# A GRU step whose fp32 product of reset gate and old state is computed on GpSimd

### Which function is being tuned?

```python
def step(H, xs):
    xz, xr, xh = xs
    Z = jax.nn.sigmoid(xz + H @ Whz.T + bhz)
    R = jax.nn.sigmoid(xr + H @ Whr.T + bhr)
    H_tilda = jnp.tanh(xh + R * H @ Whh.T + bhh)      # (R * H) @ Whh.T
    H_new = Z * H + (1.0 - Z) * H_tilda
    Y = H_new @ Whq.T + bhq
    return (H_new, Y)
_, Ys = jax.lax.scan(step, h0, (Xz, Xr, Xh))          # 128 steps, H: 16 x 128
```

### What does the change do?

The fp32 product `rh` of reset gate and old state is taken out of VectorE's program and put into GpSimd's, which now runs through the same ticks and waits in each GRU step for the reset gate (`g_rs`). VectorE keeps the fp16 product `rh_hi` and, before it computes the remainder, waits for its own `rh_hi` and for GpSimd's `rh`.

```diff
@@ gpsimd
             pool.tensor_tensor(b_s[:, 2, :, :], b_r1[:, :, :], b_s[:, 1, :, :], ALU.subtract).then_inc(split_b, 1)
+            pool.wait_ge(split_b, 5)
+
+            def tick(k, par, rnn, front, scan, gru, y_, ffn, pair):
+                c3, odd = k - 3, 1 - par
+                if gru:
+                    for j in range(CT):
+                        n = CT * c3 + j
+                        start = isinstance(c3, int) and c3 == 0 and j == 0
+                        before = cond[:, :] if start else hg[:, odd, j - 1, :] if j else hg[:, par, CT - 1, :]
+                        pool.wait_ge(g_rs, n + 1)
+                        pool.tensor_tensor(rh[:, :], g_r[:, :], before, ALU.mult).then_inc(g_rh, 1)
+
+            run_ticks(pool, tick)
@@ vector
                         dve.wait_ge(g_rs, n + 1)
                         dve.tensor_tensor(rh_hi[:, :], g_r[:, :], before, ALU.mult).then_inc(g_rh16, 1)
-                        dve.tensor_tensor(rh[:, :], g_r[:, :], before, ALU.mult).then_inc(g_rh, 1)
...
                     if gru:
+                        dve.wait_ge(g_rh16, n + 1)
                         dve.wait_ge(g_rh, n + 1)
                         dve.tensor_tensor(rh_lo[:, :], rh[:, :], rh_hi[:, :], ALU.subtract).then_inc(g_rlo, 1)
```

### Where does the old version spend its time?

The page is one execution under the profiler, slowest core; times in us unless marked ns, Lnnn a source line. Parts: engine busy times, 40 slices in busy tenths (PEclk is TensorE's granted clock), DMA queues, the critical chain, the costliest instruction groups (busy, mean ns, idle before and its releaser), DMA issues.

```text
span 520.8 us, 14295 instructions
## 1 busy us (share of the span) xinstructions
PE 446.7 (86%) x4868; PEld 332.3 (64%) x4868; DVE 360.8 (69%) x2082; ACT 281.7 (54%) x1332; POOL 10.7 (2%) x21
## 2 busy tenths in 40 slices
PE   4489899999898998688899999998998998997765
PEld 1177787778765555477667667667767767765532
DVE  3967656665842266888878878888888788777451
ACT  2354555555433556555765665765665765643534
POOL 2500000000000000000000000000000000000000
PEclk9979999999999999555555555555555555555556
DMA  7200000000000000000000000000000000000000
GB/s 247 50 2 3 1 0 0 0 0 1 1 2 2 0 1 2 2 2 1 3 2 8 4 2 11 0 0 10 0 0 10 0 0 13 1 2 11 2 1 20
DMA packets 6237, 5.43 MB, mean 10 GB/s; under 512 B 2514, under 2 KB 5268, under 8 KB 6196
## 3 DMA queue, kind: packets, MB, share of 16 engines
q1 hardware_dynamic: 5476, 4.57, 2.9%
q10 hardware_dynamic: 720, 0.34, 0.2%
HBM read 3.86 MB, written 1.05 MB: 9 GB/s over the span
## 4 chain that ended last, share of the span: by engine, by line
PE 67%; DVE 21%; ACT 6%; issue 4%; DMA 1%; DVEq 0%; ACTq 0%
PE psum L594 7%; PE psum L565 6%; PE psum L556 5%; PE psum L583 4%; PE psum L444 4%; PE psum L423 4%; PE psum L486 3%; PE psum L562 2%; PE psum L546 2%; PE psum L566 2%; PE psum L479 2%; PE psum L630 2%; PE psum L681 2%; PE psum L352 2%; PE psum L403 2%
## 5 line engine op out<-in xcount | busy, mean ns | idle before, releaser
L807 ACT ACTIVATE g_r<-psum 128x16 f32<-128x16 f32 x128 | 23.5, 184 | 77.1 <-PE psum L566 76.3
L562 PEld LDWEIGHTS psum<-hg_hi,w_lo 128*128 128x128 f16 x254 | 26.7, 105 | 57.3 <-DVE hg_hi L1308 52.0
L562 PE MATMUL psum<-hg_hi,w_lo 128*128 128x16 f16 x254 | 45.3, 189 | 20.3 <-DVE hg_hi L1308 19.2
L1250 DVE TENSOR_TENSOR rh_hi<-g_r,hg 128x16 f16<-128x16 f32 x127 | 22.2, 174 | 36.0 <-ACT g_r L807 32.5
L827 ACT ACTIVATE g_ht<-psum 128x16 f32<-128x16 f32 x128 | 23.6, 184 | 39.6 <-PE psum L566 37.4
L594 PE MATMUL psum<-relu,w_d 128*64 128x256 f32 x128 | 43.5, 658 | 1.2 <-ACT relu L868 1.2
L563 PE MATMUL psum<-hg_hi,w_hi 128*128 128x16 f16 x254 | 41.5, 174 | 0.0
L816 ACT ACTIVATE h_rnn<-psum,b_rnn 128x16 f32<-128x16 f32 x128 | 35.7, 279 | 10.6 <-PE psum L566 10.2
L565 PE MATMUL psum<-hg_lo,w_lo 128*128 128x16 f16 x254 | 37.7, 182 | 3.1
L724 ACT ACTIVATE kbd<-psum,kmask 128x128 f32<-128x128 f32 x128 | 36.8, 390 | 0.0
L711 ACT ACTIVATE xx<-psum 128x256 f32<-128x256 f32 x42 | 16.3, 388 | 37.5 <-PE psum L353 37.5
(11 more groups left out here) (219 smaller groups left out, 1413.6 us busy)
## 6 DMA issues: line engine op xcount, KB each, us to landing
x_all<-in_x SPq DMA_DIRECT2D x4, 256.0 KB, 5.8
out_t<-x_all SPq DMA_DIRECT2D x8, 128.0 KB, 1.9
w_ff<-in_w_ff SPq DMA_DIRECT2D x1, 512.0 KB, 5.8
rep_f<-in_rep SPq DMA_DIRECT2D x1, 512.0 KB, 6.2
w_rec<-in_w_rec SPq DMA_DIRECT2D x1, 256.0 KB, 6.5
c_w<-in_c_w ACTq DMA_DIRECT2D x1, 192.0 KB, 5.0
w_qkv<-in_w_qkv SPq DMA_DIRECT2D x1, 192.0 KB, 5.0
w_gx<-in_w_gx SPq DMA_DIRECT2D x1, 192.0 KB
```

Source lines behind the costliest of these rows:

```text
L562: pe.matmul(ps, w_lo[:, w, :], hi, start=False, stop=False, skip_group_check=True)
```

### How fast was the old version?

| | before |
|---|---|
| time, median of 3 runs | 521.99 us (521.56, 521.99, 526.97) |
| span of the profiled execution | 520.8 us |
| TensorE (PE) busy | 446.7 us, 86% |
| VectorE (DVE) busy | 360.8 us, 69%, 2082 instructions |
| ScalarE (ACT) busy | 281.7 us, 54% |
| GpSimd (POOL) busy | 10.7 us, 2%, 21 instructions |
| chain that ended last | PE 67%, DVE 21%, ACT 6%, issue 4% |
| mean granted clock of TensorE | 0.697 of full speed |

### Did it help?

Run time went up by 1.3%.

The kernel with the change takes 529.07 us (median of 4 runs, 527.45 to 535.14), the kernel before in the same comparison 524.48 us (4 runs, 521.56 to 527.04). The ratio is 1.0129, with a 95% interval of 1.0079 to 1.0179: slower by about 1.3%.

A forecast was written before the change was run, and what follows sets the result against it. The prediction took the change to act on the GRU's recurrence, where TensorE waits for the remainder. From 522 us it took 1.4 for the freed slot and added 2.5 for GpSimd: 523 us, range 516 to 534.

The forecast's parts named there:

- GpSimd's hand-over: GRU step, reset gate to remainder: 0.08 us to GpSimd, 0.16 us product, 0.08 us back, 0.32 us in all, as before.
- The first term: Hand-over from the reset gate to GpSimd before its product: 0.08 us, from GpSimd's gaps between its own dependent products.
- the other two: GpSimd's product of 16 elements, estimated at 0.16 us, and the hand-over from it to the remainder, 0.08 us.
- The charge for GpSimd: GpSimd waking from another engine's signal and reading memory beside a busy VectorE: 0.06 us in 41 steps, 2.5 us.
- The number of steps: TensorE waits for the remainder in 41 of 128 steps; in the others its queued work hides a shift.
- The freed slot: One VectorE issue slot removed per step: up to 0.09 us gained where VectorE is late, 16 of 128 steps, 1.4 us.
- The likeliest case: Whole kernel: no change beyond 1%, 523 us, chance 0.53.
- slower by over 1%: Whole kernel: the change makes it slower by over 1%, chance 0.35.
- GpSimd taking 0.15 us more: Strongest way to the other side: VectorE stalls in order at the remainder, some 80 steps wait, 12 us, making 534 us.

### Why the prediction held in part, and why the change is slower

**The cause of the loss.** The change is 1.3% slower (529.07 us against 524.48 us, ratio 1.0129) because of the order of two waits on VectorE, not because GpSimd is slow. The change made VectorE wait for its own fp16 product and for GpSimd's fp32 product ahead of the remainder. In the trace of the change the late wait, for GpSimd's product, is an EVENT_SEMAPHORE of its own ahead of the remainder (L1275, 128 records, 21 ns in the median), and the early one is that in 15 steps only (L1274). In positions 1, 2, 5 and 6 the remainder starts 0.10 us after the product that it needs, where it was 0.03 us; TensorE's last two matmuls of the candidate, the tanh and the new state come later by the same 0.07 us. From the first to the last reset gate of the GRU, 72 of 127 steps are longer by 0.05 us or more, 5.6 us in all; two of them, 0.5 us together, stand out by more than this delay, and the other 70 by 0.07 us each. Position 4 of the 8 steps of a chunk gives back 0.6 us, and small changes in the rest make it 5.2 us. Two runs show the cause. With the two waits in the other order, and GpSimd still computing, the kernel took 523.94 us, ratio 1.0019 (0.9974 to 1.0064). With the second wait put into the kernel before and GpSimd left idle, the same positions lost the same 0.06 to 0.07 us, 4.7 us in the GRU; that kernel took 535.44 us, ratio 1.0191, because three pauses of another kind came on top, 8.0 us.

**GpSimd's hand-over, forecast as 0.08 + 0.16 + 0.08 = 0.32 us from the gate to the remainder.** The total was nearly right, by luck: with the waits swapped it is 0.33 to 0.34 us, against 0.33 us in the kernel before. The first term was met (0.08 us); the other two were off and cancelled: the product takes 0.22 us and not 0.16, the hand-over back 0.03 to 0.04 us and not 0.08.

**The charge for GpSimd, 0.06 us in 41 steps or 2.5 us.** This is the step that failed. It was put down to GpSimd's waking and to memory beside a busy VectorE, and no run shows such a cost: GpSimd starts 0.08 us after the gate, and its product ends 0.30 us after it, as VectorE's had. The size per step was nearly met (0.07 us), but by another cause. The line of the diff that cost the time, the added wait for VectorE's own product, was in view and given no price.

**The number of steps.** The 41 steps in which a weight load was seen waiting for the remainder were taken as those that can lose. That reading of the trace was wrong. In the kernel before the load starts 0.05 us after the remainder's end in 113 of 128 steps, so the remainder releases it there; in most of these TensorE had other matmuls almost until then, and the view named no wait. In 72 a step became longer by 0.05 us or more. With the product computed twice on GpSimd the remainder came another 0.18 us later, and all 127 steps were longer.

**The freed slot, 1.4 us in 16 steps.** It gave 0.6 us: in position 4, where VectorE itself is late, 0.05 and not 0.09 us a step. That the slot is worth more where nothing replaces the product was shown by leaving it out (the remainder taken from the gate itself): ratio 0.9905, 6.3 us less in the GRU. With the product on GpSimd the remainder starts no earlier than before, 0.33 us after the gate in most positions even with the waits swapped.

**The result as a whole.** The time of 529.07 us lies within the range given (516 to 534), on its slow side. The likeliest case, no change beyond 1%, was narrowly missed by the ratio of 1.0129, whose interval begins below 1%; slower by over 1% had been given 0.35. The range reached that far for a reason that did not come true: GpSimd taking 0.15 us more in each of some 80 steps, 12 us. What came was 0.07 us in some 70 steps, from a wait on VectorE. So the range held by its width, not by its mechanism.

### What carries over to other kernels?

When an instruction waits for two things, look in the trace for which of the two waits has a record of its own ahead of it, and try the order in which that is the early one; here the order of two source lines was worth 5 us of 524. An offload to another engine gains only what its hand-over leaves: 0.08 us to start, 0.22 us of product and 0.04 us back are as long as the 0.33 us that VectorE took from the gate to the remainder with both products its own. The steps that show a wait for a value today are not all that will pay when it comes later: look also for work that starts right behind that value with no wait shown.

### What was not expected of the hardware?

A late wait with a record of its own cost 0.07 us on VectorE (0.10 us from the producer's end to the start, and 0.03 without) behind each of three producers: behind GpSimd with the change, behind VectorE itself with the second wait alone, and behind ScalarE's tanh where the new state was made to wait for GpSimd too.

Adding one wait per step to VectorE's program without taking an instruction away brought three pauses that the kernel before does not have: with the second wait alone VectorE stands 8.7 us in three places, at the head of its loop, and goes on 2.5 to 2.8 us after the reset gate was ready. In the same run the instruction queue moved more (part 3 of the page with that wait alone; in the kernel before it is 18 packets and 0.15 MB):

```profile
q14 instruction: 34, 0.28, 0.2%
```

The packets fall where the pauses are. Between 310 and 434 us, which holds the three jumps back of the loop in both kernels (COMPARE_BRANCH of VectorE at 320.2, 358.1 and 396.0 before, at 325.0, 366.2 and 407.4 with the second wait alone, there one at each pause), that queue moves nothing in the kernel before, and with the second wait alone it moves 15 packets, of the 16 that came on top over the span (part 3 for this window):

```profile
q14 instruction: 15, 0.12, 0.4%
```

At each pause two packets start, from 0.3 us before its head to 0.7 us after it, and the second ends 1.6 to 1.8 us before VectorE goes on. The run in which GpSimd computed beside VectorE's own product added two waits a step, and it has the same three places, 13.4 us in all, and 35 packets over the span. From one of these jumps to the next the traces hold 281 records of VectorE before and with the change, those of its waits and registers among them, 297 with the second wait alone and 313 in that run. So the queue named "instruction" moved packets around the jump back in the two kernels with the longer loop. That it is the length, and that VectorE stands for these packets, is the author's reading and not shown: no run here changed the length alone, and the packets fill only a part of each pause. The change itself swaps one instruction for another on VectorE (2444 records in both kernels) and has 19 packets.

"issue" in the chain of waits rose from 4% to 25% with the change, but it is 28% with the waits swapped, where the time is that of before; it is no measure of the loss. A fp32 product of VectorE beside one of GpSimd took 0.20 us and not 0.17, and the remainder then came 0.03 us later; with the two products of this change side by side (VectorE's is the fp16 one) the mean was 0.179 us against 0.174 and did not show in the time.
